# One 128-partition transfer in place of two 64-partition ones for each load of replicated fields

## What was changed

A load of replicated fields was two transfers, one for each half of the partitions, of the same tiles. Now it is one transfer into all 128 partitions. Its source pattern has an outermost dimension of 2 with a step of 20 fields (the two halves), then one of 64 with a step of 0 (the copies), then the columns of n tiles. The last load of a chunk has three tiles, and its fourth tile, field 19 in both halves, has a transfer of its own with two dimensions of step 0. The counts that VectorE waits for follow: one completion of a load rather than two, two rather than three for the last one.

```diff
-            def tiles_to(tensor, rows, at, n):
-                return tensor[rows, at:at + n, :].rearrange("p t c -> p (t c)")
+            def tiles_to(tensor, at, n):
+                return tensor[:, at:at + n, :].rearrange("p t c -> p (t c)")
...
-                sp.dma_start(tiles_to(x0_rep, slice(0, KEPT), at, 4),
-                             fields_from(c, 4 * k, (0, KEPT), (0, 1), 4)).then_inc(loaded, 16)
+
                 n = 3 if k == 4 else 4
-                sp.dma_start(tiles_to(x0_rep, slice(KEPT, 128), at, n),
-                             fields_from(c, TILES + 4 * k, (0, KEPT), (0, 1), n)).then_inc(loaded, 16)
+                sp.dma_start(tiles_to(x0_rep, at, n),
+                             fields_from(c, 4 * k, (TILES, 2), (0, KEPT), n)).then_inc(loaded, 16)
                 if k == 4:
-                    sp.dma_start(x0_rep[KEPT:128, at + 3, :],
-                                 fields_from(c, SHORT_K, (0, KEPT), (0, 1))).then_inc(loaded, 16)
+                    sp.dma_start(x0_rep[:, at + 3, :],
+                                 fields_from(c, SHORT_K, (0, 2), (0, KEPT))).then_inc(loaded, 16)
...
-                                dve.wait_ge(x0_loaded[p.chunk % 2][k], 16 * (3 if k == 4 else 2) * times)
+                                dve.wait_ge(x0_loaded[p.chunk % 2][k], 16 * (2 if k == 4 else 1) * times)
```

More of the change, by code:

```diff
@@ L374, in load_layer0 @@
                 sp.dma_start(own_sb[:], fields_from(c, 0, (1, 32), (0, 4))).then_inc(own_loaded, 16)
-                sp.dma_start(tiles_to(shifts, slice(0, 128), 0, SHIFTS_0),
+                sp.dma_start(tiles_to(shifts, 0, SHIFTS_0),
                              fields_from(c, 0, (1, 32), (SHIFTS_0, 4), SHIFTS_0)).then_inc(shifts_loaded, 16)
```

## What the kernel has to compute

```python
e = jnp.stack([tbl_0[ids[:, 0]], ..., tbl_38[ids[:, 38]]], axis=1)   # (2048, 39, 16)
x0 = xk = e
for idx, (W, b) in enumerate([(w0, b0), (w1, b1), (w2, b2)]):         # W: (39, fields of xk, 128)
    z = jnp.einsum('bhd,bkd,hks->bsd', x0, xk, W) + b[None, :, None]
    z = relu(z)
    if idx != 2:
        xk = z[:, :64, :]                                             # 64 fields go on
        direct.append(z[:, 64:, :])
    else:
        direct.append(z)
logit = jnp.sum(jnp.concatenate(direct, axis=1), axis=-1)
...
```

## The kernel as it stood

| | before |
|---|---|
| time, median of 3 runs | 2587.24 us (2563.74 to 2589.1) |
| the profiled execution's own time | 2578.11 us |
| its span in the profile | 2576.3 us |
| TensorE matmuls busy | 2431.9 us, 94% of the span |
| VectorE busy | 2069.6 us, 80% |
| ScalarE busy | 1214.4 us, 47% |
| GpSimd busy | 1934.3 us, 75% |
| moved by DMA | 507.19 MB, mean 197 GB/s |

### Its profile

One profiled execution on the slowest core, in us unless ns is written; L12 is line 12 of the kernel. 1 busy time (PEld: TensorE's weight loads), 2 busy tenths in 40 slices (PEclk: granted clock), 3 DMA queues, 4 the chain that ended last, 5 costly groups with the idle time before them and its releaser, 6 DMA issues.

```text
span 2576.3 us, 30984 instructions
## 1 busy us (share of the span) xinstructions
PE 2431.9 (94%) x7772; PEld 1449.2 (56%) x7772; DVE 2069.6 (80%) x1994; ACT 1214.4 (47%) x1426; POOL 1934.3 (75%) x1208
## 2 busy tenths in 40 slices
PE   3899999999999999999999999999999999899998
PEld 1455555655555555555555555655556556566564
DVE  3788886888868988788887988888986988878884
ACT  1254554445444555444544454454544545445452
POOL 7587786888868878787877877877886878765553
PEclk9999999999999999999999999999999999999999
DMA  7999997999979999899998999979998899979990
GB/s 202 213 206 198 209 210 166 215 201 205 206 163 214 212 208 208 182 206 209 215 215 176 207 197 207 215 174 212 210 211 195 201 197 210 201 168 214 201 206 11
DMA packets 136193, 507.19 MB, mean 197 GB/s; under 512 B 31157, under 2 KB 49053, under 8 KB 90669
## 3 DMA queue, kind: packets, MB, share of 16 engines
q1 hardware_dynamic: 115965, 499.61, 87.3%
q0 software_dynamic: 20000, 5.16, 1.9%
q10 hardware_dynamic: 16, 0.01, 0.0%
HBM read 496.85 MB, written 7.82 MB: 196 GB/s over the span
## 4 chain that ended last, share of the span: by engine, by line
POOL 28%; PE 28%; issue 22%; DMA 14%; SPq 4%; DVE 3%; ACT 1%; POOLq 0%; DVEq 0%; ACTq 0%
POOL prod_lo L469 16%; PE acc L819 14%; POOL emb L452 12%; DMA shifts<-x_dram 9%; DMA x_dram<-h 4%; PE acc L843 4%; PE acc L827 3%; PE acc L829 3%; DVE prod L601 3%; SPq L372 2%; PE spare L777 1%; ACT prod_hi L704 1%; PE spare L775 1%; SPq L388 0%; SPq L385 0%
## 5 line engine op out<-in xcount | busy, mean ns | idle before, releaser
L469 POOL TENSOR_TENSOR prod_lo<-prod,prod_hi 128x1024 fp32r<-128x1024 f32 x562 | 1332.2, 2386 | 459.6 <-ACT prod_hi L704 454.9
L601 DVE TENSOR_TENSOR prod<-x,x_rep 128x1024 f32<-128x1024 f32 x1152 | 1334.8, 1216 | 154.5 <-PE acc L843 73.1
L819 PE MATMUL acc<-prod,w_whole 128*128 128x512 f32 x2944 | 1402.1, 597 | 0.3
L704 ACT CAST prod_hi<-prod 128x1024 fp32r<-128x1024 f32 x562 | 588.8, 1048 | 764.6 <-DVE prod L601 637.0
L819 PEld LDWEIGHTS acc<-prod,w_whole 128*128 128x128 f32 x2944 | 559.2, 191 | 422.1 <-issue 349.8
L843 PE MATMUL acc<-prod_lo,w_hi 128*128 128x512 f32 x1316 | 641.2, 556 | 35.4 <-POOL prod_lo L469 35.4
L827 PE MATMUL acc<-prod_hi,w_hi 128*128 128x512 f32 x1316 | 596.8, 454 | 71.4 <-ACT prod_hi L704 71.1
L452 POOL DMA_INDIRECT emb<-table,ids_sb x585 | 558.0, 954 | 137.7 <-issue 117.2
L829 PE MATMUL acc<-prod_hi,w_lo 128*128 128x512 f32 x1316 | 522.5, 397 | 0.0
L843 PEld LDWEIGHTS acc<-prod_lo,w_hi 128*128 128x128 f32 x1316 | 246.8, 191 | 293.1 <-issue 210.4
L601 DVE TENSOR_TENSOR prod<-x,shifts 128x1024 f32<-128x1024 f32 (+1 forms) x192 | 194.9, 1043 | 229.5 <-DMA shifts<-x_dram 195.4
(11 more groups left out here) (49 smaller groups left out, 663.9 us busy)
## 6 DMA issues: line engine op xcount, KB each, us to landing
x_rep<-x_dram SPq DMA_DIRECT2D x576, 512.0 KB, 19.2
shifts<-x_dram SPq DMA_DIRECT2D x64, 1280.0 KB
x_rep<-x_dram SPq DMA_DIRECT2D x64, 384.0 KB
own_last_sb<-x_dram SPq DMA_DIRECT2D x64, 256.0 KB
shifts<-x_dram SPq DMA_DIRECT2D x64, 256.0 KB
shifts<-x_dram SPq DMA_DIRECT2D x256, 64.0 KB
own_sb<-x_dram SPq DMA_DIRECT2D x64, 256.0 KB
emb<-table,ids_sb POOLq DMA_INDIRECT x585
```

Source lines behind the costliest of these rows:

```text
L469: nc.gpsimd.tensor_tensor(prod_lo[:, p:p + 2, :], prod[:, p:p + 2, :], prod_hi[:, hi:hi + 2, :].bitcast(f32), ALU.subtract).then_inc(pool_ ...
L601: nc.vector.tensor_tensor(to, x.unsqueeze(1).to_broadcast([128, n, COLS]), operand, ALU.mult).then_inc(prod_ready, 1)
L704: nc.scalar.copy(prod_hi[:, hi:hi + 2, :], src).then_inc(hi_ready, 1)
L819: last = nc.tensor.matmul(z, w_whole[:, k, :], prod[:, ring + i, :], start=first and i == 0, stop=final and i == len(g.tiles) - 1)
```

## Expected

The prediction took two DMA engines carrying each replicated load as the bound: 7,540 us for 64 chunks plus 460 us for other loads, all compute hidden, giving 8,000 us, range 6,300 to 11,500.

## Timing with the edit

The kernel now needs 177.5% more time.

| | before | after |
|---|---|---|
| time, median of 4 runs | 2580.85 us (2563.74 to 2589.1) | 7158.65 us (7141.19 to 7161.72) |
| the profiled execution's span | 2576.3 us | 7159.9 us |
| granted TensorE clock, mean | 0.987 | 0.693 |

The ratio after to before is 2.7747, 95% interval 2.7585 to 2.791: the changed kernel takes 4,578 us more.

A forecast was written before the change was run, and what follows sets the result against it.

The forecast's parts named there:

- Two engines carry a whole load and fourteen idle: Loads of replicated fields: dealt to DMA engines along the source pattern's outermost count, 64 before and 2 now.
- All compute hides behind it: Whole kernel: compute adds no time beside the two engines' transfers, so the total is 8,000 us.
- The rate of one engine: Replicated loads: 22.25 GB/s an engine, a sixteenth of 356; two move 5.24 MB in 118 us, 64 chunks 7,540 us.
- The other loads: Loads other than replicated fields: 164 MB, still spread over 16 engines, cost each of the two engines 460 us.
- The slower rate of 13.4 GB/s an engine: Replicated loads at the steady rate before: 13,300 us; thought less likely, as half the partitions were written at a time.
- The strongest way to the other side: Replicated loads: 16 engines write 128 partitions at up to 356 GB/s; TensorE alone bounds, near 2,390 us; faster given 0.17.
- The shifts waits: VectorE's waits for the shifts load, 195.4 us: they go if all 16 engines still share each load.
- on no chain: Queue engine: the change saves about five issues a chunk there, and that engine is on no chain.

## Review

### Why the prediction was right in its cause and off in two terms

The main cause is shown. With an outermost count of 2 in its source pattern, each load of replicated fields runs on two of the 16 DMA engines. A stretch of such loads shows a DMA share of 0.13 and 53 to 54 GB/s, where the kernel before moved some 210 GB/s at a full share; exactly two packets of the load queue are in flight for 6,025 of the 7,160 us. 5.24 MB a chunk at 54 GB/s take 97 us, 64 chunks 6,214 us, and no compute is long enough to matter beside that. Swapping the two outer dimensions of the pattern, with nothing else altered, brought the time from 7,158.65 to 2,466.37 us; a count of 4 gave 4,098.73 us; and the old pair of transfers, each with its copies written as 2 x 32, gave 7,182.19 us.

The Trainium skill, "DMA: Bandwidth & Descriptors", section "Why a DMA increments its semaphore by 16 and not by 1", says that the number of engines is the largest up to 16 that divides the slowest dimension of both patterns, and that a hardware queue takes the lowest-numbered ones. The shares of 0.13 at a count of 2 and 0.27 to 0.29 at 4 agree, and so does the kernel with two transfers of count 2: its pairs never overlapped.

Point by point:

- "Two engines carry a whole load and fourteen idle", argued from the outermost count falling from 64 to 2: right.
- "All compute hides behind it": right. TensorE is busy 42% of the span after 94%, and VectorE waits 4,805 us (3,456.7 + 1,348.1) for replicated fields.
- The rate of one engine was the first term that was mis-sized: 22.25 GB/s was assumed, one sixteenth of the 356 GB/s of a window with weight loads. Two engines ran at some 27 GB/s each, and sixteen of them moved 418 GB/s with the dimensions swapped, so 356 GB/s was not the most that they can do. The term was 7,540 us and measures 6,214 us (64 x 5.24 MB / 54 GB/s; 6,331 us at 53 GB/s).
- The other loads were put at 460 us on those two engines, as if all of them spread over 16. What is left beyond the replicated loads is 945 us (7,158.65 - 6,214), 968 us with two transfers of count 2, and 992 us with a count of 4 (4,098.73 - 64 x 5.24 MB / 108 GB/s). One part of it can be estimated. Of these loads, four `shifts` loads of 64 KB a chunk have an outermost count of 4 in their source, before the change as after it. On four engines their 16.8 MB put 4.2 MB on each of the two in place of 1.0 MB, some 117 us more at 27 GB/s. These loads could have tested the rule before the change: in the kernel before, exactly four packets of the load queue are in flight for 138 us. The rest was not divided further. The two errors go opposite ways, +1,326 and -485 us, and leave 8,000 us predicted 841 us above the time; that they partly cancel is luck.
- The slower rate of 13.4 GB/s an engine, which would have given 13,300 us, was rightly set aside: with two transfers of count 2, which also write half of the partitions each, two engines ran at 27 GB/s each (54 GB/s). The row that it was read from, 1231 to 1235 us of the kernel before, shows mostly 2 KB pieces of the layer 0 loads. A window in which the replicated fields pass has nearly the same rate, 210 GB/s:

```profile
1226.50:1230.50 4.00, 4.00 (x20) 2.73 (x19) 3.93 (x6) 2.64 (x3) 4.00 (x2) 1.00 1.00 210
```

- The strongest way to the other side, sixteen engines sharing each 128-partition load, was put at 2,390 us. It did not happen in the change. With the dimensions swapped it did, and gave 2,466 us. The shifts waits went as foreseen, from 212.2 us (195.4 and 16.8) to 11.6 us (6.3 and 5.3). But VectorE's product waits for TensorE's matrix products grew: with the two largest such waits of either kernel, from 138 us (81.6 and 56.1) to 239 us (172.4 and 66.6). TensorE is then busy 2,400.4 us, 97% of the span. The estimate took a wait away without asking what stands next behind it, and 2,390 us was less than the 2,431.9 us for which TensorE was busy before.
- The queue engine was said to be on no chain. The page of the kernel before gives it 4% of the chain. The five issues saved, some 0.47 us each, are 150 us in all and small beside 4,578 us.

Of the change's two parts one was run alone, and it loses by itself. The one-field tile's transfer, 256 KB of 5,120 KB a chunk, took the kernel from 2,584.11 to 2,907.22 us, because the next chunk's shifts load stands behind it in the same queue. The joined large loads were not run alone.

The chain of waits named the queue engine for 94%. That was the place where the delay showed and not its cause. Issues of unchanged lines stretched as well (14.38 us for one of 256 KB), while the joined load with its dimensions swapped issued in 538 ns. So a long issue is read here as waiting for the transfers ahead of it; how much room the queue has was not measured.

What the swapped order gains over the kernel before, 4.7% (0.9534, 0.9499 to 0.9569), shows that joining the halves has a value of its own once all engines share a load: 418 GB/s against 210 GB/s in windows with these loads alone. In that variant the two fields alternate over the partitions, so the weights and the kept fields would have to be laid out the same way; this was not tried. Nor was it separated whether the higher rate comes from writing all partitions at once or from reading two fields at once. Neither seems to be the whole of it: 2 KB pieces, most of them of layer 0 loads, which are the same in both kernels and mostly write all partitions, also took longer in the kernel before (median 145 ns, against 84 ns with the dimensions swapped), and why is open. The Trainium skill, "SBUF — State Buffer", section "Door 1: The DMA port swizzle (why [64,N] ≈ [32,N])", says that partitions 0 to 63 reach only half of the 16 ports, with some 196 to 218 GB/s. The 210 GB/s of the half loads before agrees with it.

### What to carry to other kernels

Before merging transfers, read the outermost dimension of the source pattern: here a count of 2 in place of 64 left two of 16 DMA engines at work and made the kernel 2.77 times as slow, with the same bytes and fewer issues. A DMA share that sits near 2/16 or 4/16 (here 0.13, and 0.27 to 0.29) while the queue is never empty is the sign of it; a long issue on the queue engine is its echo. If two halves must be joined, put the copies outermost and the halves inside, and lay out the consumer for that; a kernel with the consumer laid out so was not run.

### What the hardware showed that was not expected

- One DMA engine keeps its rate whether two, four or sixteen are at work on a load into all partitions: an 8 KB piece, which is what one packet moves, takes 309 ns (median of the trace's packet records) with counts of 2 and 4 and with the dimensions swapped, which is 26.5 GB/s. In the kernel before, where sixteen engines write one half at a time, it takes 607 ns, 13.5 GB/s; two engines that write one half take 309 ns again.
- The queue engine stood still in an issue for up to 35.9 us with the slow transfers ahead of it, and so also delayed the loads that the change left alone (14.38 us for one of them).
- The granted TensorE clock fell to 0.50, the lower of its levels (1.2 GHz), after a stretch of 17 us (from 3532 us) with 6.19 us of matrix products at 0.60, and its mean over the run to 0.693. Matmul busy time grew from 2,431.9 to 2,977.9 us, which cost nothing here because TensorE waited for loads.
